# A fourth batch gets a merged matrix, two sums become one operation, and the calls are ordered anew

### What does this kernel compute?

```python
# x (8, 128, 512), mask (8, 512, 512) of 0 and 1, coeff (8,), W (512, 512), b (512,)
output = jnp.einsum('bsi,oi->bso', hidden_states, W) + b
sign = (2 * mask - 1).astype(hidden_states.dtype)
diff = jnp.einsum('bsi,bio->bso', hidden_states, sign)
h = output + diff * coeff[:, None, None]
# feed-forward, F = 1376, on all tokens of h
up = h @ W_up.T
gate = silu(h @ W_gate.T)
return x + (gate * up) @ W_down.T
```

### What was edited?

`M_TYPE` and `LESS_C` take in batch 4, so that it goes through `less_c`, `make_m`, `m_high`, `m_low`, `project` and `evacuate_h`, no longer through `make_sign`, `project_w`, `project_sign`, `add_bias` and `add_sign`. In `t_raw` the places of T1 and T3 are exchanged, and T3 = B22 - T3' and T2 = B22 - T1 are formed in one VectorE operation of twice the size, three operations a batch instead of four. The calls in all five lists stand in a new order; the core of it is shown.

```diff
-M_TYPE = (5, 6, 7)
-LESS_C = (5, 6, 7)
+M_TYPE = (4, 5, 6, 7)
+LESS_C = (4, 5, 6, 7)
-T1, B22, T2, T3, T4 = range(5)
+T3, B22, T1, T2, T4 = range(5)
...
@@ SyncE, loads
             load_x(0)
-            load_x(1)
             load_w(2)
             load_w(3)
-            load_gate(1)
+            load_x(1)
             load_bias()
+            load_mask(0)
             load_x(2)
-            load_mask(0)
             load_mask(1)
             load_gate(0)
+            load_x(3)
             load_coeff()
-            load_x(3)
-            load_x(4)
+            load_mask(4)
+            load_gate(1)
             load_mask(2)
             load_mask(3)
             load_x(5)
-            load_mask(4)
+            load_x(4)
             load_mask(5)
...
@@ ScalarE
             def less_c(b, i):
                 a.wait_ge(s_coeff, 2)
+                if b == BH + 1:
+                    a.wait_ge(s_hw, 1)
...
             def t_high(b):
-                a.wait_ge(s_t, 4 * (b - BH + 1))
+                a.wait_ge(s_t, 3 * (b - BH + 1))
...
@@ VectorE
             def t_sums(b):
-                n = 4 * (b - BH)
+                v.wait_ge(s_hTraw, b + 1)
+                n = 3 * (b - BH)
                 b11, b21 = raw_a[:, 0:2, tokens(b)], raw_a[:, 2:4, tokens(b)]
-                v.wait_ge(s_hTraw, b + 1)
-                nc.vector.tensor_tensor(t_raw[:, T3, :, :], t_raw[:, B22, :, :], t_raw[:, T1, :, :],
+                nc.vector.tensor_tensor(t_raw[:, T1, :, :], t_raw[:, T3, :, :], b11, ALU.subtract).then_inc(s_t, 1)
+                v.wait_ge(s_t, n + 1)
+                b22 = t_raw[:, B22, :, :].unsqueeze(1).broadcast_to([P, 2, 2, S])
+                nc.vector.tensor_tensor(t_raw[:, T3:T2 + 1:3, :, :], b22, t_raw[:, T3:T1 + 1:2, :, :],
                                         ALU.subtract).then_inc(s_t, 1)
-                v.wait_ge(s_t, n + 1)
-                nc.vector.tensor_tensor(t_raw[:, T1, :, :], t_raw[:, T1, :, :], b11, ALU.subtract).then_inc(s_t, 1)
                 v.wait_ge(s_t, n + 2)
-                nc.vector.tensor_tensor(t_raw[:, T2, :, :], t_raw[:, B22, :, :], t_raw[:, T1, :, :],
-                                        ALU.subtract).then_inc(s_t, 1)
-                v.wait_ge(s_t, n + 3)
                 nc.vector.tensor_tensor(t_raw[:, T4, :, :], b21, t_raw[:, T2, :, :], ALU.subtract).then_inc(s_t, 1)
...
             scale_coeff()
             add_sign(0)
             split_x(3)
-            add_bias(1)
+            make_m(4, 0)
+            make_m(4, 1)
+            m_low(4, 0)
             make_sign(2, 0)
             add_sign(1)
             split_hT(0)
             add_bias(2)
-            split_x(4)
+            add_bias(3)
             make_sign(3, 0)
-            add_bias(3)
             split_hT(1)
             add_sign(2)
-            make_sign(4, 0)
+            m_low(4, 1)
+            add_sign(3)
+            split_x(4)
             split_x(5)
-            add_sign(3)
+            make_m(5, 0)
             split_hT(2)
-            make_m(5, 0)
-            add_bias(4)
+            split_hT(3)
             make_m(5, 1)
-            split_hT(3)
-            add_sign(4)
+            evacuate_h(4)
...
@@ TensorE
             warm_up(12)
             project_w(0)
             project_w(1)
-            project_w(2)
             project_sign(0)
             project_sign(1)
             transpose_h(0)
+            project_w(2)
             project_w(3)
             transpose_h(1)
             project_sign(2)
             project_sign(3)
             transpose_h(2)
-            project_w(4)
-            transpose_h(3)
-            project_sign(4)
             p1_early(0)
             p1_early(1)
+            transpose_h(3)
+            project(4)
             p1_late(0)
             p1_late(1)
             p1(2)
             p2(0)
+            project(5)
             transpose_h(4)
             p2(1)
-            project(5)
             p1(3)
...
```

More of the change, by code:

```diff
@@ L260, in _ @@
             load_x(5)
-            load_mask(4)
+            load_x(4)
             load_mask(5)
+            load_x(6)
             load_gate(2)
-            load_x(6)
+            load_gate(3)
             load_mask(6)
+            load_gate(4)
             load_x(7)
-            load_gate(3)
-            load_gate(4)
             load_mask(7)
             load_gate(5)
+            load_gate(6)
             load_raw(0)
-            load_gate(6)
             load_gate(7)
@@ L386, in _ @@
             s1(1)
+            s3(0)
             s4(0)
             s1(2)
+            s3(1)
             s2(1)
+            s2(2)
             s4(1)
-            s2(2)
-            s3(1)
             s3(2)
@@ L397, in _ @@
             s3(3)
+            s1(4)
             s4(3)
             s3(4)
-            s1(4)
             s2(4)
             s4(4)
+            s3(5)
             s1(5)
             s2(5)
-            s3(5)
+            s1(6)
+            s2(6)
             s4(5)
             s3(6)
-            s1(6)
-            s2(6)
             s4(6)
+            s1(7)
+            s3(7)
             ds(0)
-            s1(7)
             s2(7)
-            s3(7)
+            s1(8)
             s4(7)
-            s1(8)
-            s3(8)
             s2(8)
             s4(8)
-            ds(1)
+            s3(8)
             s1(9)
+            s3(9)
             s2(9)
             s4(9)
-            s3(9)
-            ds(2)
+            ds(1)
             s1(10)
             s2(10)
+            s4(10)
             s3(10)
-            s4(10)
+            ds(2)
             ds(3)
@@ L607, in _ @@
             split_w(3)
+            split_x(1)
             split_x(2)
             gate_hi(0)
+            split_x(3)
+            less_c(4, 0)
+            less_c(4, 1)
+            m_high(4, 0)
+            gate_hi(1)
+            split_hT(0)
+            m_high(4, 1)
+            split_hT(1)
             less_c(5, 0)
-            split_x(3)
             less_c(5, 1)
-            split_hT(0)
             split_x(4)
-            gate_hi(1)
-            split_hT(1)
             split_x(5)
@@ L619, in _ @@
             split_hT(3)
+            m_high(5, 0)
             gate_hi(2)
-            m_high(5, 0)
             less_c(6, 0)
-            less_c(6, 1)
             keep_p1(0)
+            split_x(6)
             keep_p1(1)
             m_high(5, 1)
+            less_c(6, 1)
             m_high(6, 0)
+            gate_hi(3)
+            silu_a(0)
             m_high(6, 1)
-            gate_hi(3)
-            split_x(6)
-            gate_hi(4)
+            split_x(7)
             keep_p1(2)
             take_hT(4)
+            gate_hi(4)
             less_c(7, 0)
-            silu_a(0)
-            less_c(7, 1)
[L637 to L641, removed]
+            silu_a(1)
+            t_high(4)
+            keep_p1(3)
+            m_high(7, 0)
+            gate_hi(5)
+            keep_p1(4)
+            take_hT(5)
+            less_c(7, 1)
             silu_a(2)
-            take_hT(5)
-            keep_p1(4)
-            m_high(7, 1)
+            keep_p1(5)
             gate_hi(6)
-            keep_p1(5)
             silu_a(3)
-            split_x(7)
+            silu_a(4)
             gate_hi(7)
@@ L652, in _ @@
             keep_p1(6)
-            silu_a(4)
-            gate_hi(8)
+            m_high(7, 1)
             take_hT(6)
             keep_p1(7)
+            gate_hi(8)
+            t_high(6)
             silu_a(5)
+            silu_a(6)
             gate_hi(9)
-            t_high(6)
-            silu_a(6)
+            keep_p1(8)
+            take_hT(7)
+            gate_hi(10)
             weights_hi(0)
-            take_hT(7)
-            keep_p1(8)
-            gate_hi(10)
             keep_p1(9)
             t_high(7)
+            keep_p1(10)
             silu_a(7)
             seed(0)
-            keep_p1(10)
             silu_a(8)
@@ L672, in _ @@
             silu_a(9)
+            silu_a(10)
+            seed(1)
             take_u4(0)
             weights_hi(1)
-            silu_a(10)
-            seed(1)
             weights_hi(2)
@@ L681, in _ @@
             take_u4(1)
-            af0_hi(0)
             take_u2(2)
+            dform_hi(0)
+            gate_b(1)
             weights_hi(3)
             take_u4(2)
-            gate_b(1)
+            af0_hi(0)
             seed(3)
@@ L690, in _ @@
             gate_b(2)
-            af0_hi(1)
[L692 to L697, removed]
+            seed(4)
+            take_u4(3)
+            take_u2(4)
+            weights_hi(5)
+            gate_b(3)
+            take_u4(4)
+            af0_hi(1)
             seed(5)
-            take_u4(4)
             weights_hi(6)
@@ L705, in _ @@
             take_u2(6)
-            weights_hi(7)
+            af0_hi(2)
             gate_b(5)
@@ L709, in _ @@
             take_u4(6)
+            weights_hi(7)
             weights_hi(8)
-            take_u2(7)
             gate_b(6)
             seed(8)
-            af0_hi(2)
+            take_u2(7)
```

(180 more changed lines are left out.)

7 lines of the change are left out of this document (2 added, 5 removed).

### Where does the old version spend its time?

One profiled execution on the slowest core, in us unless ns is written; L12 is line 12 of the kernel. 1 busy time (PEld: TensorE's weight loads), 2 busy tenths in 40 slices (PEclk: granted clock), 3 DMA queues, 4 the chain that ended last, 5 costly groups with the idle time before them and its releaser, 6 DMA issues.

```text
span 205.1 us, 2520 instructions
## 1 busy us (share of the span) xinstructions
PE 200.1 (98%) x888; PEld 163.0 (79%) x888; DVE 155.6 (76%) x176; ACT 115.8 (56%) x154; POOL 61.5 (30%) x64
## 2 busy tenths in 40 slices
PE   7999999999999999999999999999999999999994
PEld 5577789788888888888878888888887888888882
DVE  0733998999998914589696398689989999799611
ACT  4515726988988747637646438088067646536000
POOL 2215360000403062461969955940600000000000
PEclk9999999999999999999999999999999999999999
DMA  6999989644252198403331106000000010012032
GB/s 204 276 411 397 376 236 365 193 151 143 70 173 82 30 348 328 167 0 102 105 102 28 76 0 206 3 0 0 2 0 3 0 51 0 0 52 104 0 125 79
DMA packets 8940, 25.59 MB, mean 125 GB/s; under 512 B 1120, under 2 KB 1376, under 8 KB 8800
## 3 DMA queue, kind: packets, MB, share of 16 engines
q1 hardware_dynamic: 8496, 24.78, 34.9%
q10 hardware_dynamic: 432, 0.66, 0.9%
HBM read 23.33 MB, written 2.10 MB: 124 GB/s over the span
## 4 chain that ended last, share of the span: by engine, by line
PE 88%; DMA 5%; SPq 3%; issue 1%; ACT 1%; DVE 0%; DVEq 0%
PE q L1134 77%; DMA coeff<-coeff_dram 5%; PE q L1192 1%; SPq L208 1%; PE q L1162 1%; PE q L1163 1%; PE q L1177 1%; PE q L1181 1%; PE q L1176 1%; PE q L1146 1%; PE q L1149 1%; PE q L1143 1%; SPq L202 1%; SPq L214 1%; SPq L199 0%
## 5 line engine op out<-in xcount | busy, mean ns | idle before, releaser
L1134 PE MATMUL q<-ft_hi,w_hi 128*128 128x512 f32 x110 | 34.0, 390 | 0.0
L1134 PE MATMUL q<-ft_hi,w_lo 128*128 128x512 f32 x110 | 33.9, 389 | 0.0
L1134 PE MATMUL q<-ft_lo,w_hi 128*128 128x512 f32 x110 | 33.8, 389 | 0.0
L857 DVE TENSOR_TENSOR w_lo<-s_raw,w_hi 128x1280 fp32r<-128x1280 f32 x11 | 19.2, 1743 | 7.9 <-ACT w_hi L519 7.9
L1134 PEld LDWEIGHTS q<-ft_hi,w_hi 128*128 128x128 f32 x110 | 20.6, 188 | 4.6 <-DVE q L867 0.3
L1134 PEld LDWEIGHTS q<-ft_lo,w_hi 128*128 128x128 f32 x110 | 20.6, 188 | 4.3
L1134 PEld LDWEIGHTS q<-ft_hi,w_lo 128*128 128x128 f32 x110 | 20.6, 188 | 4.3
L519 ACT CAST w_hi<-s_raw 128x1280 fp32r<-128x1280 f32 x11 | 14.0, 1269 | 14.2 <-PE q L1134 14.0
L338 POOL TENSOR_TENSOR s_raw<-s_raw 128x256 f32<-128x256 f32 x11 | 10.7, 977 | 32.9 <-DMA s_raw<-gate_up_dram 32.9
L1134 PE MATMUL q<-af_lo,df_hi 128*128 128x512 f32 x70 | 19.5, 391 | 0.0
L1134 PE MATMUL q<-af_hi,df_lo 128*128 128x512 f32 x70 | 19.4, 389 | 0.0
(11 more groups left out here) (120 smaller groups left out, 409.0 us busy)
## 6 DMA issues: line engine op xcount, KB each, us to landing
mask<-mask_dram SPq DMA_DIRECT2D x16, 512.0 KB, 9.3
s_raw<-gate_up_dram SPq DMA_DIRECT2D x11, 512.0 KB, 3.3
g_raw<-gate_up_dram SPq DMA_DIRECT2D x11, 256.0 KB, 3.1
d_raw<-down_dram SPq DMA_DIRECT2D x1, 2816.0 KB, 10.9
xT<-xT_dram SPq DMA_DIRECT2D x8, 256.0 KB, 7.9
yT_dram<-y SPq DMA_DIRECT2D x7, 256.0 KB, 2.0
w<-w_dram ACTq DMA_DIRECT2D x2, 256.0 KB, 4.1
w<-w_dram SPq DMA_DIRECT2D x2, 256.0 KB, 5.6
```

What stands on the lines that cost most here:

```text
L857: nc.vector.tensor_tensor(w5_lo[:, c % 2, :, :, :], s_raw[c % 2][:, 3:8, :, :], w5_hi[:, c % 2, :, :, :].bitcast(f32), ALU.subtract).then_ ...
L1134: return nc.tensor.matmul(out, stationary, moving, start=start, stop=True, skip_group_check=True)
```

### What were the times without the change?

| what | before |
|---|---|
| median of 3 runs | 206.69 us (206.48 to 207.14) |
| the profiled execution's own time | 206.88 us |
| its span in the profile | 205.1 us |
| TensorE (PE) busy | 200.1 us, 98% |
| VectorE (DVE) busy | 155.6 us, 76% |
| ScalarE (ACT) busy | 115.8 us, 56% |
| GpSimd (POOL) busy | 61.5 us, 30% |
| TensorE's granted clock | full in all 40 slices |

### Faster or slower?

The edit cost 1.9% of the run time.

| | before | after |
|---|---|---|
| median | 206.58 us | 210.56 us |
| ratio to before, 95% interval | | 1.0193 (1.0154 to 1.0232) |
| span of the profiled execution | 205.1 us | 207.6 us |
| TensorE busy, matmuls | 200.1 us, 888 | 199.4 us, 880 |
| VectorE busy | 155.6 us | 161.2 us |

The change makes the kernel 1.9% slower, 4.0 us at the median. The profiled execution of the changed kernel took 209.35 us, the shortest of those measured (209.35 to 212.21 us), so its trace shows the loss at its smallest. The ratios of this document leave out three slow runs: 210.83 and 211.01 us of the ten with a pair of calls exchanged in the kernel before (mean granted clock 0.984), and 251.1 us of the five with both waits taken away (0.756).

The account below looks back on a forecast made before the run. The prediction took TensorE to bound the kernel from about 6 us; 14.8 us of work behind add_sign(0) at 19.2 us put p1_late 0.7 us earlier, so 206.69 less 0.7 gave 206.0 us, range 204.9 to 207.1.

Parts of the forecast that it names:

- Eight matmuls go: TensorE, batch 4: 20 matmuls of 512 columns go and 12 come; the eight fewer, 0.23 us each, are worth 1.8 us.
- the only bound: From about 6 us TensorE bounds the kernel: busy all 10.00 us between 30 and 40 us, VectorE 9.31.
- VectorE's 3 us more: VectorE gets two make_m and two m_low for lesser work: about 3 us more, net, counted just in time.
- the merged matrix's place ahead of the signs: Batch 4's merged matrix stands ahead of the signs of batch 2; counted as just in time.
- p1_late 14.8 us behind it: TensorE behind add_sign(0): 52 matmuls (11.9 us), four transpositions (1.4), p1_early (1.5); p1_late at 34.0 instead of 34.71 us.
- little idle time: VectorE has little idle time where it gets about 3 us more work, net.
- The load order has the same bytes ahead of coeff: Load queue: coeff, landing at 18.25 us behind 4 MB of transfers, keeps the same bytes ahead in the new order.
- TensorE waits some 2 us for the first transposition: Before the first transposition: add_sign(0) needs coeff and ends no earlier than 19.2 us; TensorE waits some 2 us.
- The strongest way to the other side: VectorE delivers signs, transposed h or low parts late; TensorE waits 1.5 to 2 us more before 45 us: 207.7 us; slower 0.22.

### Why was the prediction wrong?

The forecast was 206.0 us (204.9 to 207.1), faster by 0.3%; measured were 210.56 us, 1.0193 times the kernel before (1.0154 to 1.0232). The main cause: in the new order of loads and calls VectorE delivers two things late in the first 28 us, the low part of x of batch 0 and h of batch 1. TensorE stands still for 2.86 and 0.76 us and runs at half clock behind the first wait, and that is more than the 1.8 us of matmuls that batch 4's merged matrix saves. The second wait goes back to the load queue, which stands still for the mask of batch 4; with that taken away about half of the loss was gone.

`p1_late` is the call from which TensorE's lists hold the same matmuls in both kernels. Where it starts, and how long the rest takes, says on which side of it a loss arises (times of one execution in us; the ratio is of all runs):

| kernel | p1_late starts | from there to the last matmul | ratio to before |
|---|---|---|---|
| before | 34.71 | 167.0 | |
| changed | 36.60 | 167.6 | 1.0193 |
| changed, mask of batch 4 in a place of its own | 36.87 | 167.5 | 1.0091 |
| the same, and x's low part ahead of w's second tile | 35.27 | 167.5 | 1.0068 |
| changed, start ordered as before | 33.94 | 169.8 | 1.0135 |
| before, with 3.6 us of spare VectorE work | 35.66 | 168.8 | 1.0118 |

- **Eight matmuls go, 0.23 us each, worth 1.8 us.** Right as a size: 888 matmuls became 880, and they run 0.23 us apart. TensorE was busy 99 to 100% of the time from 20 to 60 us, which is why it looked like the only bound.
- **VectorE's 3 us more, and the merged matrix's place ahead of the signs, were counted as just in time, at no cost.** This is the step that failed. The forecast put the first transposition at 19.2 us and p1_late 14.8 us behind it, at 34.0 us; p1_late started at 36.60 us. Of these 2.6 us, 1.2 arise ahead of the first transposition, which came at 20.40 us: VectorE's list does w's second tile first, which waits for its data until 7.39 us, and the low part of x behind it took 1.77 instead of 0.68 us, beside a GpSimd subtraction. TensorE idled 2.86 us, and the next eleven matmuls took 4.2 us, where at 0.23 us each they take 2.5. The other 1.4 us arise behind the first transposition (16.2 instead of 14.8 us): 0.9 ahead of the second one, as VectorE adds up h of batch 1 only behind two make_m, an m_low and a sign half, whose masks come late (21.04 to 26.37 us), and the rest in gaps of under 0.1 us each that the sum left out.
- **VectorE has "little idle time".** Right, and not followed up. Busy time by stretch (PE, PEld, DVE, ACT, POOL), first of the kernel before, then of the changed one:

```profile
20.00:40.00 20.00, 19.74 (x105) 16.07 (x103) 18.77 (x25) 13.54 (x22) 5.02 (x4) 1.00 0.89 306
40.00:60.00 20.00, 20.00 (x94) 16.52 (x93) 19.61 (x26) 17.68 (x28) 2.41 (x3) 1.00 0.36 119
```

```profile
20.00:40.00 20.00, 19.14 (x102) 15.57 (x101) 18.04 (x24) 14.92 (x22) 4.08 (x3) 1.00 0.89 319
40.00:60.00 20.00, 20.00 (x93) 16.22 (x93) 19.86 (x25) 18.76 (x28) 1.67 (x2) 1.00 0.44 148
```

  VectorE had 1.6 us free in these 40 us. Two make_m and two m_low add 5.0 us (1.28 and 1.22 each); a sign half (0.95), a bias addition (0.7) and an add_sign (0.74) go and an evacuate_h (0.7) comes, about 3.3 us net, and the joint operation in t_sums gives back some 0.2 us a batch. How much lead the change eats is seen at evacuate_h(5), whose result the transposition on TensorE needs; first the kernel before, then the changed one:

```profile
46.79 0.68 DVE L829 TENSOR_TENSOR h_sb<-q,bias 128x512 f32<-128x512 f32 x1
...
50.59 0.60 PE L1192 MATMUL q<-ident,h_sb 128*128 128x128 f32 x4
```

```profile
51.85 0.69 DVE L834 TENSOR_TENSOR h_sb<-q,bias 128x512 f32<-128x512 f32 x1
...
52.96 0.60 PE L1197 MATMUL q<-ident,h_sb 128*128 128x128 f32 x4
```

  From start to start the lead fell from 3.8 to 1.1 us, although TensorE itself was later. No wait came of it in the changed kernel, where TensorE never waits for VectorE behind p1_late. But the room is small. Three spare VectorE operations of 3.6 us, put into the kernel before with no other change, cost 2.4 us (ratio 1.0118, 1.0093 to 1.0143), more than the 1.8 us that the matmuls are worth. Four spare copies of some 4 us on ScalarE cost nothing (0.9994, 0.9973 to 1.0014). With the merged matrix kept and the start ordered as before, p1_late came 0.77 us earlier than in the kernel before and the kernel still took 208.96 us (1.0135, 1.0082 to 1.0188), with TensorE waiting at 38 and 52 us behind VectorE and ScalarE.
- **The load order has the same bytes ahead of coeff.** For coeff this was right: where VectorE waited for it, with x's low part put first, it landed at 17.1 us, and in the kernel before at 18.25 us. What stands behind it was not counted: mask 4 shares its place with mask 1, so its load can be issued only once the signs of batch 1 are made (17.0 us). The queue is worked in order, so the gate weights and masks 2 and 3 waited too, and from 15 to 20 us 109 GB/s were moved instead of 395. The forecast read the list as bytes and not as waits. With a place of its own for mask 4 the changed kernel took 208.9 instead of 210.56 us (ratio 1.0091, 1.0057 to 1.0124, instead of 1.0193, 1.0154 to 1.0232): about half of the loss.
- **TensorE waits some 2 us for the first transposition, as coeff holds it until 19.2 us.** Right where the start runs freely: with x's low part ahead of w's second tile on VectorE it came at 19.12 us, after a wait of 1.1 us. Most of that wait is a VectorE operation on coeff, though, which took 1.16 instead of 0.16 us beside a GpSimd subtraction. In the changed kernel TensorE was late itself and did not wait there. Taking the earlier wait for x away alone gave nothing (1.0193 again), as TensorE then waited 3.2 us before the second transposition. With mask 4 in a place of its own as well the time was 208.05 us (1.0068, 1.0039 to 1.0096); against 1.0091 (1.0057 to 1.0124) without it the intervals overlap, so how much this wait is worth stays open.
- **The strongest way to the other side: VectorE delivers late, TensorE waits 1.5 to 2 us more, 207.7 us.** The direction, the engine and the place were named. TensorE waited 3.6 us for VectorE in the changed kernel and 0.4 in the one before, so the price was too low; the load queue was not in it, nor the half clock, and 0.22 was a low chance for an engine busy 96% of the time from 20 to 60 us.

The parts do not add up to 4.0 us and cannot: the waits lie in series, and one hides part of the next. What is shown is that the wait for mask 4 takes 1.7 us of it by the medians (210.56 against 208.9 us) and 2.1 by the ratios. What is left with both waits taken away (1.0068) is not put down to one cause: TensorE still idles 2.8 us ahead of p1_late there, against 0.4 in the kernel before. How much of the changed kernel's loss is VectorE's additional work as such stays open too: behind p1_late it cost at most 0.6 us. Whether an order exists in which the merged matrix gains was not tried.

### What carries over to other kernels?

Where one engine is at 99% and a second at 96% in the same stretch, a change that moves work from the first to the second has to be priced on the second too: compare the lead of the second engine's results over their use with the first one's savings. Read a list of loads with the waits in it: one load that waits for a shared buffer holds up all behind it, and what is needed first belongs ahead of it. And a wait taken away alone that changes nothing has not been shown harmless: it may hide another one, so take both away together. Where work is moved between engines and lists are reordered at once, price each new place in the lists: here the new places of a few calls in the first 28 us cost more than the saving.

### What did the runs show of the hardware?

- TensorE's granted clock fell from 2.4 to 1.2 GHz after 2.86 us of waiting (0.50 from 10 to 13 us) and, in the changed kernel with the low part of x put ahead of w's second tile on VectorE, after 3.2 us of waiting (0.50 from 30 to 32 us); behind the first of these waits the matmuls of 512 columns stood 0.43 instead of 0.23 us apart. The Trainium skill, "TensorE: Matmul & The Clock Gate", section "HAM oscillation — how this bites in real kernels", describes idle stretches that bring the clock back to half; the traces agree. In the changed kernel with 25 instead of 12 warm-up matmuls the granted clock was 1.00 from 10 to 15 us, and still 1.00 behind a later wait of 2.6 us; the time was 210.59 us, so nothing came of it while the wait for the mask of batch 4 stood behind.
- VectorE subtractions of 128x512 that take 0.68 us alone took 1.77 us where a GpSimd operation ran beside them, here the low part of x of batch 0 and of batch 2 in the changed kernel:

```profile
16.66 1.47 POOL L332 TENSOR_TENSOR g_lo<-g_raw,g_hi 128x512 fp32r<-128x512 f32 x1 [0.22 <-ACT g_hi L461]
...
16.91 1.77 DVE L798 TENSOR_TENSOR xa_lo<-xT,xa_hi 128x512 fp32r<-128x512 f32 x1
```

  GpSimd's operation ends at 18.13 us, VectorE's at 18.68, some 0.6 us later: as if it had begun only then. The Trainium skill, "SBUF — State Buffer", section "SBUF: two separate sides", says of the port pair that the two engines share that one instruction holds it for its whole length and the other waits; the trace agrees.
